# Attention: two groups of heads share one PSUM bank, and VectorE copies the weighted sums out

### What does this kernel compute?

```python
q = x @ Wq
k = x @ Wk
v = x @ Wv
latent_kv = (k + v) @ W_down_kv
qh, kh, vh = heads(q), heads(latent_kv @ W_up_k), heads(latent_kv @ W_up_v)   # (16, 16, 512, 8)
scores = einsum('bhqd,bhkd->bhqk', qh, kh) * scale
scores = scores * decay                      # exp(-1e-4 * |i - j|)
attn = softmax(scores, axis=-1)
out = einsum('bhqk,bhkd->bhqd', attn, vh).transpose(0, 2, 1, 3).reshape(B, S, 128)
return out @ Wo
...
x = x + layernorm(attention(layernorm(x)))   # then a gated MLP, a state space model, experts
```

### What was edited?

The 32 columns of `V` now hold nine used columns at 0 for an even group and at 9 for an odd group, with zeros elsewhere, so that two groups of four heads add into the same bank: eight products of `weighted` in a row fill `O`, and a batch has two halves instead of four groups. `O` is copied twice a batch, by VectorE, right after the correction of tiles 3 and 19. `out_T`, `invert` and `normalise` run twice a batch on the doubled contents; the values are written into `V` by two copies instead of one.

```diff
+    SHARED, HALVES = 2, GROUPS // 2
+    FILL = SUMS // HALVES
+    ONE = HD + 1
...
-        ORDER = ("v", "OT3", "headsT", "rows", "OT0", "xT", "OT1", "q", "k", "OT2")
+        ORDER = ("v", "OT1", "headsT", "rows", "xT", "OT0", "q", "k")
...
+        shared = [[V[p].rearrange("p c (a k j) e -> p k (c a) j e", a=HALVES, k=SHARED)[:, k] for k in range(SHARED)]
+                  for p in range(2)]
+        def clear_values(pool, p):
+            even, odd = shared[p]
+            for dst in (even[..., ONE:VC], odd[..., 0:ONE], odd[..., 2 * ONE:VC]):
+                pool.memset(dst, 0.0).then_inc(init, 1)
+            for dst in (even[..., HD:ONE], odd[..., ONE + HD:2 * ONE]):
+                pool.memset(dst, 1.0).then_inc(init, 1)
...
             # ScalarE
-            def evacuate(sums):
-                act.wait_ge(pv_done, sums)
-                act.activation(Osb[:], O[:], ACT.Copy).then_inc(o_free, 1)
...
-                    if n % 8 == 1 and not (first and n == 1):
-                        evacuate(t * SUMS + n // 8 * NT)
...
             # TensorE
-                                   probs[(2 * m + j // 2) % KEPT][:, j % 2, :], start=(kb == 0), stop=(kb == NT - 1),
-                                   skip_group_check=True)
+                                   probs[(2 * m + j // 2) % KEPT][:, j % 2, :], start=(m % FILL == 0),
+                                   stop=(m % FILL == FILL - 1), skip_group_check=True)
...
-                            if m % NT == 0 and not (first and m == 0):
-                                pe.wait_ge(o_free, t * GROUPS + m // NT)
+                            if m % FILL == 0 and not (first and m == 0):
+                                pe.wait_ge(o_free, t * HALVES + m // FILL)
                             weighted(m, p)
...
-                        out_T(t * GROUPS - 1, at("OT3"))
+                        out_T(t * HALVES - 1, at("OT1"))
...
-                    if n == 15:
-                        out_T(t * GROUPS, at("OT0"))
...
                     if n == 21:
-                        out_T(t * GROUPS + 1, at("OT1"))
+                        out_T(t * HALVES, at("OT0"))
...
-                    if n == 30:
-                        out_T(t * GROUPS + 2, at("OT2"))
...
             # VectorE
+            def evacuate(sums):
+                v.wait_ge(pv_done, sums)
+                v.tensor_copy(Osb[:], O[:]).then_inc(o_free, 1)
             def take_values(n, p):
-                take(n, V[p][:, :, :, 0:HD], M[:].rearrange("p (c h d) -> p c h d", c=NT, d=HD))
+                src = M[:].rearrange("p (ca k j d) -> p k ca j d", k=SHARED, j=HG, d=HD)
+                v.wait_ge(m_full, n)
+                for k in range(SHARED):
+                    op = v.tensor_copy(shared[p][k][..., k * ONE:k * ONE + HD], src[:, k])
+                op.then_inc(m_free, 1)
...
-                    if n == 3 and not first:
-                        v.wait_ge(pv_done, t * SUMS)
+                    if n % (TILES // 2) == 3 and not (first and n == 3):
+                        evacuate(t * SUMS + n // 2 - 1)
...
-                    if n in (16, 22, 31):
-                        g = (n - 16) // 6
-                        invert(at(f"OT{g}"), g, t * 2 + 1 if g == 0 else None)
-                    if n in (17, 23, 31):
-                        g = (n - 17) // 6
-                        normalise(e + g, g)
+                    if n == 22:
+                        invert(at("OT0"), 0, t * 2 + 1)
+                    if n == 23:
+                        normalise(e, 0)
```

More of the change, by code:

```diff
@@ L339, in attention @@
         FIRST = dict(xT=1, q=2, v=3, xT1=4, q1=5, k1=6)
-        ORDER = ("v", "OT3", "headsT", "rows", "OT0", "xT", "OT1", "q", "k", "OT2")
-        ORDER_FIRST = ("v", "OT0", "xT", "OT1", "q", "k", "OT2")
+        ORDER = ("v", "OT1", "headsT", "rows", "xT", "OT0", "q", "k")
+        ORDER_FIRST = ("v", "xT", "OT0", "q", "k")
         AFTER_FIRST = len(FIRST) + len(ORDER_FIRST)
@@ L350, in numbered @@
             return {name: after + k + 1 for k, name in enumerate(names)}, after + len(names)
[L352 to L355, removed]
+        LINEAR = use(B - 3, "k")
+        NO_MORE_X, LINEAR = numbered(("v", "OT1", "headsT", "rows", "OT0"), LINEAR)
+        LAST_BATCH, LINEAR = numbered(("OT1", "headsT", "rows", "OT0"), LINEAR)
+        END, LINEAR = numbered(("OT1", "headsT", "rows"), LINEAR)
         def turn_of(t, name, first, ahead, more):
@@ L457, in _ @@
             sp.wait_ge(const, 32)
+        shared = [[V[p].rearrange("p c (a k j) e -> p k (c a) j e", a=HALVES, k=SHARED)[:, k] for k in range(SHARED)]
+                  for p in range(2)]
+        VALUES_READY = 10
+        def clear_values(pool, p):
[4 more added lines that the diff above has]
+                pool.memset(dst, 1.0).then_inc(init, 1)
         @block.gpsimd
@@ L469, in _ @@
                 pool.memset(placed[k], 0.0).then_inc(ident_done, 1)
-            for p in range(2):
-                pool.memset(V[p][:, :, :, HD + 1:VC], 0.0).then_inc(init, 1)
-                pool.memset(V[p][:, :, :, HD:HD + 1], 1.0).then_inc(init, 1)
+            clear_values(pool, 0)
             joined.invert(pool, 0, core.in_rstd, 0)
+            clear_values(pool, 1)
             joined.invert(pool, 1, core.in_rstd, 1)
@@ L604, in body @@
                     act.activation(probs[n % KEPT][:], S[n % RING][:], ACT.Exp).then_inc(exped, 1)
-                    if n % 8 == 1 and not (first and n == 1):
-                        evacuate(t * SUMS + n // 8 * NT)
             batches(act, body)
-            evacuate(B * SUMS)
             act.wait_ge(cast, 3)
@@ L692, in _ @@
             project(core.Wkr, FIRST["k1"])
-            pe.wait_ge(init, 4)
+            pe.wait_ge(init, VALUES_READY)
             def body(t, p, first=False, ahead=True, more=True, fresh=True):
@@ L761, in _ @@
                           start=True, stop=True).then_inc(on_pe, 1)
-            out_T(B * GROUPS - 1, END["OT3"])
+            out_T(B * HALVES - 1, END["OT1"])
             turn_weights(0)
@@ L796, in scale_keys, with invert @@
                 scale(n, u, KEY, keyed, first).then_inc(m_free, 1)
+            def evacuate(sums):
+                v.wait_ge(pv_done, sums)
+                v.tensor_copy(Osb[:], O[:]).then_inc(o_free, 1)
             def take_values(n, p):
-                take(n, V[p][:, :, :, 0:HD], M[:].rearrange("p (c h d) -> p c h d", c=NT, d=HD))
+                src = M[:].rearrange("p (ca k j d) -> p k ca j d", k=SHARED, j=HG, d=HD)
[3 more added lines that the diff above has]
+                op.then_inc(m_free, 1)
             ot = M[:].rearrange("p (c j e) -> p c j e", c=NT, j=HG)
-            def invert(n, g, checks=None):
+            def invert(n, half, checks=None):
                 v.wait_ge(m_full, n)
@@ L806, in invert, with normalise @@
                     v.wait_ge(checked, checks)
-                v.reciprocal(one_over[:, :, g * HG:(g + 1) * HG], ot[:, :, :, HD]).then_inc(inverted, 1)
-            def normalise(e, g):
+                dst = one_over[:, :, half * HEADS // 2:(half + 1) * HEADS // 2].rearrange("p c (k j) -> p c k j", j=HG)
+                sums = ot[:, :, :, 0:SHARED * ONE].rearrange("p c j (k e) -> p c k j e", e=ONE)[..., HD]
+                v.reciprocal(dst, sums).then_inc(inverted, 1)
+            def normalise(e, half):
                 v.wait_ge(inverted, e + 1)
-                dst = heads_out[:, :, g * HG * HD:(g + 1) * HG * HD].rearrange("p c (j d) -> p c j d", d=HD)
-                by = one_over[:, :, g * HG:(g + 1) * HG].unsqueeze(3).to_broadcast([P, NT, HG, HD])
-                v.tensor_tensor(dst, ot[:, :, :, 0:HD], by, ALU.mult).then_inc(m_free, 1)
+                for k in range(SHARED):
+                    g = half * SHARED + k
+                    dst = heads_out[:, :, g * HG * HD:(g + 1) * HG * HD].rearrange("p c (j d) -> p c j d", d=HD)
+                    by = one_over[:, :, g * HG:(g + 1) * HG].unsqueeze(3).to_broadcast([P, NT, HG, HD])
+                    op = v.tensor_tensor(dst, ot[:, :, :, k * ONE:k * ONE + HD], by, ALU.mult)
+                op.then_inc(m_free, 1)
             def check(b, step):
@@ L897, in _ @@
             early_norm(1)
-            v.wait_ge(init, 4)
+            v.wait_ge(init, VALUES_READY)
             take_values(FIRST["v"], 0)
@@ L907, in body @@
                     correct(t, n)
-                    e = t * GROUPS
+                    e = t * HALVES
                     second = isinstance(t, int) and t == 1
@@ L927, in body @@
                     if n == 7 and not first:
-                        invert(at("OT3"), GROUPS - 1)
+                        invert(at("OT1"), 1)
                     if n == 8 and not first:
-                        normalise(e - 1, GROUPS - 1)
+                        normalise(e - 1, 1)
                     if n == 9 and not first:
@@ L969, in _ @@
             next_norm.moments_of(v, B - 2, X[:, B - 2], core.xmean, p=0)
```

(5 more changed lines are left out.)

### Where does the old version spend its time?

One profiled execution on the slowest core, in us unless ns is written; L12 is line 12 of the kernel. 1 busy time (PEld: TensorE's weight loads), 2 busy tenths in 40 slices (PEclk: granted clock), 3 DMA queues, 4 the chain that ended last, 5 costly groups with the idle time before them and its releaser, 6 DMA issues. The chain is left out here.

```text
span 1280.5 us, 27094 instructions
## 1 busy us (share of the span) xinstructions
PE 1167.0 (91%) x7246; PEld 520.7 (41%) x7246; DVE 951.7 (74%) x2951; ACT 923.5 (72%) x1404; POOL 649.3 (51%) x1096
## 2 busy tenths in 40 slices
PE   4989999999999999997999759999979999999994
PEld 2222322222223332223566548677734444444432
DVE  5677777777777777766688986566566888888774
ACT  3879999999999999997656581555435676666664
POOL 5436566565555666524555430234143666666534
PEclk9999999999999999999999979899989999999998
DMA  5674565655666555531960012000000000000001
GB/s 156 141 129 89 103 114 107 113 104 107 107 113 117 114 107 98 109 51 37 236 206 13 1 59 74 1 0 0 0 1 1 9 9 16 16 8 17 12 15 34
DMA packets 71698, 87.94 MB, mean 69 GB/s; under 512 B 10368, under 2 KB 65190, under 8 KB 66022
## 3 DMA queue, kind: packets, MB, share of 16 engines
q1 hardware_dynamic: 69326, 85.81, 32.2%
q10 hardware_dynamic: 2296, 1.25, 0.4%
HBM read 63.83 MB, written 31.59 MB: 75 GB/s over the span
## 5 line engine op out<-in xcount | busy, mean ns | idle before, releaser
L604 ACT ACTIVATE a_probs<-a_S 128x1024 f32<-128x1024 f32 x512 | 492.3, 1034 | 44.4 <-DVE a_S L779 38.7
L779 DVE TENSOR_TENSOR a_S<-a_S,a_tables 128x256 f32<-128x256 f32 (+1 forms) x512 | 279.6, 561 | 125.3 <-PE a_S L633 120.0
L640 PE MATMUL a_O<-a_probs,a_V 128*32 128x512 f32 x2048 | 274.4, 608 | 1.8
L633 PE MATMUL a_S<-a_Qs,a_Ks 48*128 48x512 bf16 x1024 | 182.2, 388 | 19.2 <-ACT a_probs L604 15.0
L633 PEld LDWEIGHTS a_S<-a_Qs,a_Ks 48*128 48x128 bf16 x1024 | 43.8, 93 | 238.2 <-ACT a_probs L604 200.0
L2342 ACT ACTIVATE e_hid<-e_H 128x512 f32<-128x512 f32 x128 | 69.4, 594 | 48.1 <-PE e_H L2450 48.1
L2031 ACT ACTIVATE g_hid<-g_H,w_b 128x512 f32<-128x512 f32 x64 | 44.0, 687 | 57.2 <-PE g_H L2063 57.2
L485 POOL CAST w_first_parts<-a_whole 128x512 bf16<-128x512 f32 x15 | 9.1, 609 | 139.2 <-DVE a_whole L789 139.2
L2448 PE MATMUL e_H<-e_gated,w_We 64*128 64x512 f32 x256 | 73.2, 648 | 1.4 <-DVE e_gated L2560 0.9
L640 PEld LDWEIGHTS a_O<-a_probs,a_V 128*32 128x32 f32 x2048 | 40.4, 108 | 78.0 <-issue 64.1
L2459 PE MATMUL e_O<-e_hid,w_We 128*64 128x512 f32 x256 | 68.7, 609 | 0.4 <-ACT e_hid L2342 0.4
(11 more groups left out here) (433 smaller groups left out, 2449.0 us busy)
## 6 DMA issues: line engine op xcount, KB each, us to landing
a_parts_dram<-a_parts SPq DMA_DIRECT2D x62, 192.0 KB, 5.9
a_Qs<-a_parts_dram SPq DMA_DIRECT2D x60, 192.0 KB
m_taps_by_step<-h_taps SPq DMA_DIRECT2D x8, 1024.0 KB, 13.7
m_taps<-m_taps_by_step SPq DMA_DIRECT2D x8, 1024.0 KB, 4.9
a_Qs<-a_parts_dram SPq DMA_DIRECT2D x60, 128.0 KB
a_parts_dram<-w_first_parts SPq DMA_DIRECT2D x32, 192.0 KB, 2.8
a_Ks<-a_parts_dram SPq DMA_DIRECT2D x30, 192.0 KB
a_Qs<-a_parts_dram SPq DMA_DIRECT2D x68, 64.0 KB
```

Of the source, the lines that this page charges most:

```text
L604: act.activation(probs[n % KEPT][:], S[n % RING][:], ACT.Exp).then_inc(exped, 1)
L633: mm = pe.matmul(S[n % RING][:, par, :], Ks[p][rows, pr, kb * P:(kb + 1) * P], Qs[p][Q_OF(kb)][rows, pr, :], start=True, stop=True)
L640: mm = pe.matmul(O[VC * j:VC * (j + 1), :], V[q][:, kb, HG * g + j, :], probs[(2 * m + j // 2) % KEPT][:, j % 2, :], start=(kb == 0), stop ...
L779: v.tensor_tensor(s[:, :, where], s[:, :, where], wide, ALU.mult).then_inc(corrected, 1)
```

### What were the times without the change?

| what | value |
|---|---|
| median of three runs | 1287.7 us (1284.65 to 1288.15) |
| profiled execution, its span | 1280.5 us |
| the attention in it | about the first 600 us |
| busy over the span: PE, DVE, ACT, POOL | 91%, 74%, 72%, 51% |
| exponentials (ACT) | 492.3 us in 512 instructions |
| weighted sums (PE) | 274.4 us |
| scores (PE) | 182.2 us |

### What happened to the run time?

Run time went up by 1.4%.

The changed kernel takes 1303.6 us (median of four runs, 1301.57 to 1304.92), the kernel before 1286.2 us in the same comparison. The ratio is 1.0135 with a 95% interval of 1.0116 to 1.0154: slower by 17 us, where 1284 us was forecast with a range up to 1301 us.

The account below looks back on a forecast made before the run. TensorE, busy 106.3 of 110 us, was taken to set the attention's pace. A batch gains 1.3 + 0.3 us and loses 1.3 + 0.2, some 2 to 4 us in all: 1284 us, range 1266 to 1301 us.

Parts of the forecast that it names:

- The wait at tile 20: TensorE's sums after tile 19's correction: a new wait of 1.3 us a batch until VectorE's copy frees the bank.
- The wait at tile 3: Bank copy at tile 3: 1.4 us hide behind the values' product and a score, leaving about 0.2 us lost.
- The gain from the dropped transposes: TensorE loses two of four sets of transposes: 1.3 us a batch gained, about 21 us over 16 batches.
- ScalarE's dropped copies: ScalarE loses four copies a batch, 2.4 us; only part of TensorE's idle time goes, 0.3 us gained.
- VectorE's load: VectorE rises about 1.4 us a batch to 82% busy, expected to delay ScalarE but not set the pace.
- the sum: Per batch: 1.3 + 0.3 us gained, 1.3 + 0.2 us lost, 0.1 us net, uncertain by 0.3 either way.
- The way to the other side: VectorE's copy before tile 20's correction starves ScalarE, waits near 1.3 us at both halves: 1303 us; chance of slower 0.29.
- The step from the batch to the whole: From 0.1 us net gain a batch to some 2 to 4 us gained in all, over 16 batches.

### Why was the prediction wrong?

The main cause of the measured outcome is the place of VectorE's copy. It stands behind the correction of tile 19, which itself needs tile 19's scores, so TensorE, which has only this one bank for its sums, waits 1.17 us for the copy in front of its next sums, once a batch: 12.9 us in ten batches. With the copy moved ahead of that correction and nothing else, the kernel took 1289.1 us against 1303.6 us (ratios to the kernel before 1.0022 and 1.0135): about 14.5 of the 17 us came back. A batch, 34.73 us before and 35.86 us with the change, took 34.72 us.

The wait for the bank is not the whole price of that place. With ScalarE copying the shared bank a batch took 34.59 us; with a useless VectorE instruction of the same 0.68 us added there, behind the corrections of tiles 3 and 19, it took 35.18 us, as VectorE's next copy, out of the bank `M`, came later and TensorE waited 0.45 us for that. So, by difference, some 0.6 of the 1.27 us between ScalarE's copies and VectorE's come with VectorE's lateness alone, and the other 0.7 us only with the wait for the bank.

What is left of the whole time with the copy moved, 0.22% (0.02 to 0.41%), does not show in these batches. In its profiled execution the first batches lost 5 us (the fifth values' product started at 151.04 us, before the change at 146.09). Between 60 and 80 us TensorE's granted clock was 0.74 on average, against 0.91 before the change, so it stood longer at the lower of its two levels (1.2 GHz); whether the change brings that is not shown.

Point by point:

- **The wait at tile 20: right.** A wait of 1.3 us was forecast there, from a correction and a copy in a row, and 1.17 us was measured.
- **The wait at tile 3: right that it is small.** Forecast 0.2 us; in the batch read closely TensorE began its sums at 332.42, as soon as its scores were issued and the copy had ended at 332.37, and over ten batches the table counts 11 waits for the bank, about one a batch and not two. The values' product, 1.16 us, stands in between.
- **The gain from the dropped transposes: the step that failed.** The prediction said that TensorE sets the pace, since it is busy 106.3 of 110 us, and counted two sets of transposes, 1.3 us a batch or 21 us, as time won. In the kernel where ScalarE copies the shared bank, so with the transposes gone and no wait for the bank, nothing was won in the whole time: ratio 1.0010 (0.9991 to 1.0030). With the two sets put back there as work that nobody reads, it was 1.0004 (0.9988 to 1.0020), and a batch took 34.59 us with them and without. They cost nothing because in both places TensorE next waits for an exponential: its wait for exponentials was 7.1 us in 360 with them and 18.1 us without. At the batch's end, tile 0 of the next batch reuses the score buffer of tile 30, two tiles back instead of three, and waited 1.14 us without the transposes and 0.42 us with them. Where the other set had stood, the scores of tile 16 waited 0.32 us, and those of tiles 17 and 18 stretched by 0.20 us.
- **ScalarE's dropped copies: right that they give little.** The prediction allowed 0.3 us a batch. With two copies instead of four a batch was 0.14 us shorter than before (34.59 against 34.73 us), and no run shows how much of that is theirs. ScalarE's idle time for corrections took their place: 18.8 us in 360 before, 33.6 us with two copies, 42.9 us with none and VectorE's copy moved ahead.
- **VectorE's load: right in size, but put at nothing in the sum.** It rose by 1.35 us a batch, near the forecast 1.4, to 79% busy (86.6 of 110 us; 82% was forecast, though the forecast's own figures make 81%). It was expected to delay ScalarE but not to set the pace. The amount indeed cost little: with as much VectorE work but the copy moved, a batch was as short as before. The place cost more: a useless instruction of a copy's length at the copy's two places made a batch 0.59 us longer and the whole time 4.4 us.
- **The way to the other side** had the time, 1303 us, by luck. One half of it came true: VectorE's copy ahead of tile 20's correction did leave ScalarE idle, 0.77 us. But it needed a wait of 1.3 us at both halves of a batch; there is one wait, and the gain that should have paid for it hardly exists.

So the sum, 1.6 us gained and 1.5 us lost a batch, should have been 0.14 us gained (34.73 to 34.59 us with ScalarE's copies) and 1.27 us lost (34.59 to 35.86 us with VectorE's). Its loss was near; its gain was not there. The step from the batch to the whole was loose too: 0.1 us a batch is 1.6 us over 16 batches, not 2 to 4 us.

The trace of the kernel before had a hint. There, too, TensorE waited for an exponential behind the transposes of tile 30, with only tile 31's scores between:

```profile
349.93 0.66 PE L656 MATMUL a_M<-ident,a_Osb 128*128 128x128 f32 x4 [0.18 <-DVE a_whole L789]
350.51 0.39 PE L633 MATMUL a_S<-a_Qs,a_Ks 48*128 48x512 bf16 x2
351.32 0.39 PE L633 MATMUL a_S<-a_Qs,a_Ks 48*128 48x512 bf16 x2 [0.42 <-ACT a_probs L604]
```

Work taken away just ahead of such a wait only makes the wait longer.

The Trainium skill says of this reading, on the page "Perfetto Trace Analysis", section "Identifying the Most-Contended Engine", that the share of time in which matrix products run is not a good measure of how close TensorE is to its limit (its roofline), and that the busy share of the weight loads is one of two better ones. This case agrees on the first point: the products' share was 97% (106.3 of 110 us), and 1.2 us of products a batch could be dropped or put back with no effect. The weight loads' share was 30% (32.7 of 110 us); whether it is the better measure is shown by no run here.

TensorE's next sums begin the bank anew, so the program makes them wait for a semaphore until the copy has ended; what that cost here is 1.17 us a batch. The Trainium skill adds on the page "PSUM — Partial Sum Buffer", section "PSUM bank collisions raise a hardware error", that two engines may not be on the same part of a bank at once, and that semaphores have to keep them apart. No run here shows a collision.

What stays open is the pace of the batch itself. Four exponentials late in the batch, taken over half of their columns and so some 1.8 us shorter together, gained nothing: a batch stayed at 34.59 us with the shared bank copied by ScalarE and at 34.73 us in the kernel before (1284.7 us in both). With the shared bank, corrections that stand behind the keys' product and the keys' scaling then arrive last. Three engines pass each tile on through three buffers, and no run here separated what would have to be shortened together.

### What carries over to other kernels?

Before counting removed work as time won, look at what its engine does next: if that is a wait for another engine, the removed work only lengthens the wait. A cheap probe is to put the removed work back where nobody reads it; if the time stays, as it did here, its removal gained nothing. When a copy out of a single buffer moves to another engine, put it at the first point in that engine's order where its data are ready, ahead of work that depends on the waiting engine; here that order alone was worth 1.1% of the kernel. Where a change acts in a loop, read the length of one turn from the trace beside the whole time: here it showed 9.4 us over 16 turns where the whole times differed by 4.4 us.

### What did the runs show of the hardware?

A copy of 128x512 f32 from PSUM to SBUF took 681 ns on VectorE after the change and 594 ns on ScalarE before it (medians over the attention). As two copies of 128x256 the values took 0.75 us on VectorE, against 0.68 us as one. A statistics instruction of VectorE over 512 columns took 683 ns, as much as that copy, so it serves as a stand-in for it that writes only six values.
